# Summing the experts of four tiles on GpSimd over contiguous halves

## The chip, the cores and the metric

The kernel runs on all 8 cores of one Trainium2 chip. Each core computes one eighth of the output, and all run the same program. The time of a run is that of the slowest core, in microseconds (us). A core has TensorE (PE, matrix products), VectorE (DVE), ScalarE (ACT), GpSimd (POOL) and SyncE (SP, which starts transfers). Each engine works through its own queue in order, and the queues meet only at semaphores.

## The reference

The input x is 2 x 1024 x 128, in fp32. Four layers follow one another, each with a residual and a layer norm in front:

```python
x = x + attn_a(_layernorm(x))   # 8 heads, differential, causal softmax attention
x = x + ffn(_layernorm(x))      # 8 experts, one chosen for each token
x = x + attn_b(_layernorm(x))   # 2 heads of linear attention, then an MLP
x = x + ffn(_layernorm(x))

def ffn(x):                     # per token
    probs = softmax(x @ router_w + router_b)
    gate, idx = max(probs), argmax(probs)
    out_all = einsum('th,ehd->ted', x, expert_w) + expert_b
    return gate * out_all[idx]
```

The kernel computes all 8 experts for every token, multiplies each by a weight (the gate for the chosen expert, 0 for the others), and adds the eight products. This sum of eight is what the change is about.

## The kernel before

A core keeps one batch of 1024 tokens as 8 tiles of 128 tokens (partitions) by 128 features. It computes the first attention and the first expert layer for all 8 tiles, and the rest in full only for its own two tiles.

The first expert layer goes through the tiles n = 0 to 7. For each, TensorE makes the outputs of the 8 experts in two banks (`biases`, `experts`, L986 and L992). ScalarE copies them into the ring `EO`, which has two places, times the weights (`weigh`, L780, 8 instructions of 128x128), and waits first until the tile two before it has been summed. VectorE then runs `combine(n)`: one sum over the 8 experts, read with a stride of 128 elements (L1393, 1024 elements in, 128 out, into `ES`), and one add of that sum to the residual `X` (L1395).

The layer works in two halves of four tiles, as the second half of the first attention ends later. For the second half VectorE adds the projected attention (`start_later`, L1335 to L1342), takes statistics (L1200, L1203), gets rstd from GpSimd (`layer_rstd`, L485 and L486), normalises (L1208, in `norm_ffn`), and then computes the router's `logits(1)` (L1357 on) and the weights in `choose(1)` (to L1377, tile `WG`). GpSimd computes each rstd in two instructions, the second a power.

Interleaved with this, the second attention starts in pairs of tiles, placed by small tables of positions (two positions to a tile n). VectorE has `stats_pair(p)`, which waits until `X` of both tiles is there, `normalise_pair(p)` (L1208 again), `store_values(p)` (L1450) and `offsets(p)` (L1461 to L1467). GpSimd has `root_pair(p)`, which is `layer_rstd` for two tiles. TensorE has `transpose_pair(p)` (L823), `project_pair(p)` (L1035, L1040) and `feature_products(p)` (L1052, L1059). On VectorE `stats_pair(0)` stands at tile n = 2, `normalise_pair(0)` at n = 3, and `logits(1)` and `choose(1)` at n = 4. On TensorE `transpose_pair(0)` stands at n = 4, ahead of the experts of tile 4. Where TensorE would wait, `keep_busy` gives it a fixed number of products whose result nobody reads (L943).

GpSimd's queue in this part is short: rstd of the first half, a power for the last head (L604), rstd of the second half, and then the pairs.

Of the kernel before, what the change touches and what calls it, by code (L numbers as in the profile page):

```python
# [66 lines left out]
GT = 4  # L67
# [29 lines left out]
NE = 8  # L97
EH = NE // 2
RING = 2
# [15 lines left out]
ALU = mybir.AluOpType  # L115
# [64 lines left out]
for kind in "".join(ISSUE):  # L180
    n = seen.get(kind, 0)
# [6 lines left out]
def hybrid_kernel(nc, x_d, pick_d, wqT_d, wkT_d, wvT_d, woT_d, lam_d, bwq_d, bwk_d, bwv_d, bwo_d, omT_d,  # L188
                  w1_d, b1_d, w2_d, b2_d, gam_d, bet_d, rw_d, rb_d, ew_d, eb_d, out_d):
    ctx = ExitStack()  # L190
    with ctx:
        def sb(name, shape, dt=fp32):
            return ctx.enter_context(nc.sbuf_tensor(name, shape, dt))

        def sem(name):
            return ctx.enter_context(nc.semaphore(name))


        X = sb("X", [P, TB, D])
# [49 lines left out]
        def view(big, at, shape):  # L249

            n = 1
            for k in shape:
                n *= k
            flat = big[:, at:at + n]
            if len(shape) == 1:
                return flat
            names = "abcd"[:len(shape)]
            return flat.rearrange("p (" + " ".join(names) + ") -> p " + " ".join(names),
                                  **{c: k for c, k in zip(names[1:], shape[1:])})
# [22 lines left out]
        EO = view(arena, 6144, [RING, NE, D])  # L282
        ES = view(arena, 8192, [RING, D])
# [86 lines left out]
        ffn = [dict((n, sem(f"ffn{k}_{n}")) for n in (  # L370
            "var", "rstd", "xn", "xt", "xte", "lg", "sub", "exp", "w", "e", "m", "sum", "x")) for k in range(2)]
# [94 lines left out]
        def _(pool):  # L466
# [16 lines left out]
            def rsqrt(out, var, tmp, eps, done):  # L483

                link(pool.tensor_scalar(tmp, var, 1.0, eps, ALU.mult, ALU.add))  # L485
                pool.tensor_tensor(out, tmp, half_c[:, 0:1].broadcast_to(tmp.shape), ALU.pow).then_inc(done, 1)  # L486

            def layer_rstd(sems, g, tiles, eps=LN_EPS, var="var", done="rstd"):
                r = slice(tiles[0], tiles[-1] + 1)
                pool.wait_ge(sems[var], g + 1)  # L490
                rsqrt(rstd[:, r], mv[:, r, 1], ve[:, r], eps, sems[done])
# [110 lines left out]
            def root(k):  # L602
                pool.wait_ge(s_mv, k + 1)
                pool.tensor_tensor(MI[:, k, :], MV[:, k, :], half_c[:, :], ALU.pow).then_inc(s_root, 1)  # L604
# [24 lines left out]
                    scale_heads(n)  # L629
            layer_rstd(ffn[0], 0, range(0, GT))  # L630
            root(LAST)
            layer_rstd(ffn[0], 1, range(GT, TB))

            def features(t):

                pool.wait_ge(la["ex"], 4 * (t // 2 + 1))
                pool.tensor_scalar(KP[:, t, :, :].rearrange("p a b -> p (a b)"),
                                   EK[:, t, :, :].rearrange("p a b -> p (a b)"), FEAT_SCALE, FEAT_EPS,
                                   ALU.mult, ALU.add).then_inc(la["kp"], 1)
# [549 lines left out]
        def _(dve):  # L1189
            chain = [0]  # L1190

            def fence(ins):
                chain[0] += 1
                ins.then_inc(s_dve, 1)
                dve.wait_ge(s_dve, chain[0])
# [98 lines left out]
            def end_head(k, bank):  # L1294

                invert_sums(k, bank)
                divide(k, bank, s_ht)
                dve.wait_ge(s_ht, 1)
                dve.tensor_tensor(step_heads(k), map_heads(0), map_heads(1), ALU.add).then_inc(s_add, 1)
                dve.wait_ge(s_add, k + 1)  # L1300
                dve.tensor_tensor(by_tile(SQ), step_heads(k), step_heads(k), ALU.mult).then_inc(s_sq, 1)
                sum_squares(k)
                dve.wait_ge(s_hs, k + 1)
                dve.tensor_scalar(MV[:, k, :], MS[:, k, :], HEAD_GAIN ** -2 / VD, HEAD_GAIN ** -2 * ATT_EPS,  # L1304
                                  ALU.mult, ALU.add).then_inc(s_mv, 1)

            def scale_head(k):
                dve.wait_ge(s_root, k + 1)
                dve.tensor_tensor(step_heads(k), step_heads(k), head_roots(k), ALU.mult).then_inc(s_hn, 1)
# [35 lines left out]
            def ffn_dve(k, before_logits, pairs_dve):  # L1345
                f = ffn[k]
                ng, gt, t0, xbanks, lbanks, de = MOE[k]

                def b4(a):
                    return a.rearrange("p (t o) -> p t o", o=1).broadcast_to([P, gt, NE])  # L1350

                def logits(g):

                    dve.wait_ge(f["lg"], g + 1)
                    src = ps[:, lbanks[g], 0:gt * NE].rearrange("p (t e) -> p t e", t=gt)
                    lg = LG[:, g, 0:gt, :]
                    fence(dve.tensor_tensor(lg, src, rb[:, :].rearrange("p (o e) -> p o e", o=1).broadcast_to([P, gt, NE]),  # L1357
                                            ALU.add))
                    fence(dve.tensor_reduce(MX[:, 0, g, 0:gt], lg, AX.X, ALU.max))
                    dve.tensor_tensor(lg, lg, b4(MX[:, 0, g, 0:gt]), ALU.subtract).then_inc(f["sub"], 1)  # L1360

                def choose(g):


                    lg, le = LG[:, g, 0:gt, :], LE[:, g, 0:gt, :]
                    mx = [MX[:, n, g, 0:gt] for n in range(5)]
                    dve.wait_ge(f["exp"], g + 1)
                    dve.tensor_reduce(mx[1], le, AX.X, ALU.add)
                    fence(dve.tensor_reduce(mx[2], le, AX.X, ALU.max))
                    dve.reciprocal(mx[3], mx[1])  # L1370
                    fence(dve.tensor_tensor(lg, le, b4(mx[2]), ALU.is_ge))
                    dve.tensor_tensor(mx[3], mx[3], mx[2], ALU.mult)
                    fence(dve.tensor_tensor(lg, lg, rev[:, :].rearrange("p (o e) -> p o e", o=1).broadcast_to([P, gt, NE]),
                                            ALU.mult))
                    fence(dve.tensor_reduce(mx[4], lg, AX.X, ALU.max))
                    fence(dve.tensor_tensor(lg, lg, b4(mx[4]), ALU.is_equal))
                    dve.tensor_tensor(WG[:, g, 0:gt, :], lg, b4(mx[3]), ALU.mult).then_inc(f["w"], 1)  # L1377

                def weigh(n):

                    g, j = n // gt, n % gt
                    dve.wait_ge(f["w"], g + 1)
                    dve.wait_ge(f["e"], 2 * n + 1)
                    fence(dve.tensor_tensor(
                        EO[:, n % RING, 0:de, :], ps[:, 2 * (n % RING), :].rearrange("p (e d) -> p e d", e=EH),
                        WG[:, g, j, 0:de].rearrange("p (e o) -> p e o", o=1).broadcast_to([P, de, D]), ALU.mult))

                def combine(n):

                    g, j, t = n // gt, n % gt, t0 + n  # L1390
                    eo = EO[:, n % RING, :, :]
                    dve.wait_ge(f["m"], (NE - de) // EH * (n + 1))
                    dve.tensor_reduce(ES[:, n % RING, :], eo.rearrange("p e d -> p d e"), AX.X, ALU.add).then_inc(f["sum"], 1)  # L1393
                    dve.wait_ge(f["sum"], n + 1)
                    dve.tensor_tensor(X[:, t, :], ES[:, n % RING, :], X[:, t, :], ALU.add).then_inc(f["x"], 1)  # L1395

                before_logits()
                logits(0)
                choose(0)
                if k == 0:  # L1400
                    end_head(LAST, LAST_BANK)
                    scale_head(LAST)
                if de:
                    for n in range(RING):
                        weigh(n)
                for n in range(ng * gt):
                    if k == 0:
                        if n == RES_D:
                            start_later()
                        if n == NORM_AT:  # L1410
                            norm_ffn(0, 1, tiles_of(1))
                        if n == GATE_D:
                            logits(1)
                            choose(1)
                        pairs_dve(2 * n)
                        pairs_dve(2 * n + 1)
                    combine(n)

            def norm_ffn(k, g, tiles):
                f = ffn[k]  # L1420
                dve.wait_ge(f["var"], g + 1)
                dve.wait_ge(f["rstd"], g + 1)
                normalise(tiles, lambda t: FXN[:, t, :], lambda t: X[:, t, :], f["xn"])
# [12 lines left out]
            def start_later():  # L1436
                residual(1)
                pick_own()
                stats(tiles_of(1), lambda t: X[:, t, :], ffn[0]["var"])
# [151 lines left out]
```

## Time and profile before

| | us |
|---|---|
| time, median of 3 runs | 246.41 (245.75 to 246.55) |
| the profiled execution | 245.38 |
| its span on the slowest core (core 3) | 243.6 |
| spans of the 8 cores | 238.6 to 243.6 |
| TensorE busy | 191.9 (79%) |
| VectorE busy | 164.1 (67%) |
| ScalarE busy | 130.9 (54%) |
| GpSimd busy | 82.9 (34%) |
| VectorE's strided sums of experts (L1393), 10 in all | 19.0 |

The span goes from the first to the last instruction of a core, and the profiled execution's own time is 1.8 us longer. Busy shares are means over the whole span. The granted clock of TensorE is given as a share of 2.4 GHz: 1.00 is 2.4 GHz, 0.50 is 1.2 GHz. A row of a timeline can merge several instructions of one kind, then with their count.

### The profile page before, as it was taken

What the parts mean: (1) busy time and instruction counts of PE and PEld (TensorE: products, weight loads), DVE (VectorE), ACT (ScalarE), POOL (GpSimd) and SP (SyncE); (2) the same over time, 40 slices, a digit from 0 to 9 for tenths busy, and PEclk for the clock granted to TensorE, in tenths of its full rate; (3) what the DMA queues carried; (4) which work ended last, traced back from release to release, by engine and by line L of the source; (5) the groups of instructions that cost most, each with busy time, mean ns of one, the idle gap of its engine ahead of it and who ended that gap; (6) DMA issues with size and microseconds to landing.
All of it is one profiled execution on the core that took longest, in us unless ns stands there. A gap on an engine that the chain in (4) does not pass through costs nothing.

```text
span 243.6 us, 4130 instructions; the slowest of 8 cores (238.6 to 243.6 us)
## 1 busy us (share of the span) xinstructions
PE 191.9 (79%) x1489; PEld 94.9 (39%) x1489; DVE 164.1 (67%) x325; ACT 130.9 (54%) x319; POOL 82.9 (34%) x192
## 2 busy tenths in 40 slices
PE   7582445887899899889888878669899999986980
PEld 7341211232324433334232322335445447873630
DVE  3757679979999899999950110452898897443266
ACT  5047000626788887798878974213652974521231
POOL 6738560131114712673179553302030022101100
PEclk9889555579999999999999995877999999999996
DMA  5539920000000000000000000000000000000000
GB/s 132 141 111 250 211 49 3 0 1 4 4 2 4 1 3 1 3 2 5 1 1 4 1 3 0 0 1 0 3 1 0 0 0 0 3 1 0 3 0 22
DMA packets 7860, 5.91 MB, mean 24 GB/s; under 512 B 2104, under 2 KB 7360, under 8 KB 7840
## 3 DMA queue, kind: packets, MB, share of 16 engines
q1 hardware_dynamic: 6832, 4.53, 7.8%
q0 software_dynamic: 480, 0.86, 1.4%
q10 hardware_dynamic: 528, 0.26, 0.4%
q8 instruction: 12, 0.20, 0.3%
q14 instruction: 8, 0.07, 0.1%
HBM read 2.27 MB, written 0.13 MB: 10 GB/s over the span
## 4 chain that ended last, share of the span: by engine, by line
PE 38%; DVE 29%; ACT 10%; POOL 7%; issue 6%; SPq 4%; DMA 4%; POOLq 0%; DVEq 0%; ACTq 0%
DVE NP L1261 10%; PE ps L919 9%; PE ps L899 6%; ACT E L695 6%; DVE arena L1393 5%; SPq L397 4%; PE ps L872 3%; POOL arena L604 3%; PE ps L936 2%; PE ps L823 2%; DVE arena L1208 2%; PE ps L1059 2%; DMA X<-x 2%; DVE NM L1261 2%; DMA Qop<-arena 2%
## 5 line engine op out<-in xcount | busy, mean ns | idle before, releaser
L695 ACT ACTIVATE E<-ps 128x512 f32<-128x512 f32 (+2 forms) x160 | 80.0, 554 | 44.7 <-PE ps L899 43.8
L1261 DVE TENSOR_REDUCE NP<-ps 128x2 f32<-128x1024 f32 (+3 forms) x56 | 61.2, 1142 | 4.9 <-PE ps L872 2.6
L872 PE MATMUL ps<-Kop,Qop 64*128 64x512 bf16 (+3 forms) x192 | 33.3, 374 | 17.5 <-DMA Kop<-arena 6.4
L919 PE MATMUL ps<-E,Vu 128*32 128x512 f32 (+3 forms) x384 | 42.6, 523 | 0.4 <-POOL E L557 0.4
L899 PE MATMUL ps<-Qop,Kop 64*128 64x512 bf16 (+3 forms) x192 | 30.9, 346 | 8.5 <-ACT E L695 8.1
L557 POOL TENSOR_SCALAR_AFFINE_SELECT E<-E 128x512 f32<-128x512 f32 x32 | 20.3, 635 | 42.0 <-ACT E L695 42.0
L1261 DVE TENSOR_REDUCE NM<-ps 128x2 f32<-128x1024 f32 (+3 forms) x24 | 23.7, 1041 | 4.8 <-PE ps L879 4.6
L780 ACT ACTIVATE arena<-ps,WG 128x128 f32<-128x128 f32 x72 | 19.9, 394 | 9.8 <-PE ps L992 5.7
L872 PEld LDWEIGHTS ps<-Kop,Qop 64*128 64x128 bf16 x192 | 9.8, 98 | 34.2 <-DVE NP L1261 15.6
L899 PEld LDWEIGHTS ps<-Qop,Kop 64*128 64x128 bf16 x192 | 8.4, 95 | 35.3 <-ACT E L695 30.1
L992 PE MATMUL ps<-ew,arena 128*128 128x512 f32 x40 | 21.2, 653 | 0.0
L1393 DVE TENSOR_REDUCE arena<-arena 128x128 f32<-128x1024 f32 x10 | 19.0, 1898 | 0.1
L485 POOL TENSOR_SCALAR ve<-mv 128x2 f32<-128x2 f32 (+1 forms) x10 | 1.9, 194 | 45.9 <-DVE mv L1203 45.8
L604 POOL TENSOR_TENSOR arena<-arena,half_c 128x8 f32<-128x8 f32 x8 | 13.2, 1651 | 12.1 <-DVE arena L1304 11.5
L879 PEld LDWEIGHTS ps<-tri_keys,tri_rows 64*128 64x128 bf16 x256 | 12.6, 105 | 5.6 <-issue 2.2
L879 PE MATMUL ps<-tri_keys,tri_rows 64*128 64x64 bf16 x256 | 14.6, 205 | 0.0
L943 PE MATMUL ps<-Kop,identb 128*128 128x512 bf16 x53 | 13.2, 379 | 0.0
L823 PE MATMUL ps<-ident,arena 128*128 128x128 f32 x34 | 5.8, 282 | 8.0 <-DVE arena L1208 5.9
L919 PEld LDWEIGHTS ps<-E,Vu 128*32 128x32 f32 x384 | 8.0, 110 | 9.7 <-ACT E L695 5.0
L1280 DVE RECIPROCAL arena<-ps 128x16 f32<-128x16 f32 x8 | 2.1, 257 | 13.3 <-PE ps L936 13.0
L992 PEld LDWEIGHTS ps<-ew,arena 128*128 128x128 f32 x40 | 7.2, 202 | 8.6 <-issue 8.6
L1208 DVE TENSOR_SCALAR arena<-X,mv,rstd 128x128 f32<-128x128 f32 x26 | 7.4, 346 | 4.2 <-POOL rstd L486 4.2
(168 smaller groups left out, 262.6 us busy)
## 6 DMA issues: line engine op xcount, KB each, us to landing
Kop<-arena SPq DMA_DIRECT2D x12, 128.0 KB, 3.9
Qop<-arena POOLq DMA_DIRECT2D x6, 128.0 KB, 4.3
Qop<-arena SPq DMA_DIRECT2D x6, 128.0 KB, 3.9
w<-b_w SPq DMA_DIRECT2D x2, 256.0 KB, 3.9
ew<-f_ew SPq DMA_DIRECT2D x1, 512.0 KB, 5.9
X<-x SPq DMA_DIRECT2D x1, 256.0 KB, 5.0
X<-x ACTq DMA_DIRECT2D x1, 256.0 KB, 5.3
Qop<-MT SPq DMA_DIRECT2D x16, 6.0 KB
```

Source lines behind the costliest of these rows:

```text
L557: pool.affine_select(out=diag, in_=diag, compare_op=ALU.is_ge, fill=0.0, base=0, pattern=[[0, 2 * PAIR], [1, P]], channel_multiplier=-1).t ...
L604: pool.tensor_tensor(MI[:, k, :], MV[:, k, :], half_c[:, :], ALU.pow).then_inc(s_root, 1)
L695: act.activation(dst, src.rearrange("p (x q) -> p x q", x=len(heads)), ACT.Exp, scale=SCORE_SCALE).then_inc(s_exp, 1)
L780: last = act.activation(EO[:, n % RING, e, :], ps[:, b, e % EH * D:(e % EH + 1) * D], ACT.Copy, scale=WG[:, g, j, e:e + 1])
L872: last = pe.matmul(ps[:, first + h, j * width:(j + 1) * width], Qop[r, i // GT, PAIR * pair + x, i % GT * P:(i % GT + 1) * P], Kop[r, k0 / ...
L879: last = pe.matmul(ps[:, first + h, at:at + HALF], tri_rows[r, k, :], tri_keys[r, k, :], start=False, stop=k == 1)
L899: last = pe.matmul(ps[:, B_BANKS[(2 * m + h) % len(B_BANKS)], j * width:(j + 1) * width], Kop[r, kt // GT, PAIR * pair + x, kt % GT * P:(k ...
L919: last = pe.matmul(ps[col:col + 32, PV_BANK, W5 - width:W5], Vu[:, PAIR * STEPS[s][0] + x, kt, :], E[:, row % ESLOTS, 2 * x + h, W5 - widt ...
L943: pe.matmul(ps[:, bank, :], identb[:, :], Kop[:, 0, 0, :], start=True, stop=True)
L992: pe.matmul(ps[:, first + b, :], FXT[:, t * P:(t + 1) * P], ew[:, b * EH:(b + 1) * EH, :].rearrange("p e d -> p (e d)"), start=False, stop ...
L1261: dve.tensor_reduce(to[:, :, heads[0]:heads[-1] + 1, i % GT], ps[:, first:first + 2, 0:len(heads) * (k1 - k0)].rearrange("p h (x w) -> p h ...
L1393: dve.tensor_reduce(ES[:, n % RING, :], eo.rearrange("p e d -> p d e"), AX.X, ALU.add).then_inc(f["sum"], 1)
```

## The change

For tiles 0 to 3 of the first expert layer, GpSimd does what `combine` did. It has no strided sum: it adds experts 4 to 7 onto 0 to 3 (512 elements), then 2 and 3 onto 0 and 1 (256), then 1 to 0 into `ES` (128), and that to `X` (128). Each of the four waits for the one before. VectorE keeps `combine` for tiles 4 to 7 and for the second expert layer.

```diff
             layer_rstd(ffn[0], 0, range(0, GT))
             root(LAST)
+
+            def sum_experts(n):
+
+                f, eo, es = ffn[0], EO[:, n % RING, :, :], ES[:, n % RING, :]
+                pool.wait_ge(f["m"], (NE // EH) * (n + 1))
+                for half in (NE // 2, NE // 4):
+                    link(pool.tensor_tensor(eo[:, 0:half, :], eo[:, 0:half, :], eo[:, half:2 * half, :], ALU.add))
+                pool.tensor_tensor(es, eo[:, 0, :], eo[:, 1, :], ALU.add).then_inc(f["sum"], 1)
+                pool.wait_ge(f["sum"], n + 1)
+                pool.tensor_tensor(X[:, n, :], es, X[:, n, :], ALU.add).then_inc(f["x"], 1)
+
+            sum_experts(0)
             layer_rstd(ffn[0], 1, range(GT, TB))
+            for n in range(1, GT):
+                sum_experts(n)
...
                     eo = EO[:, n % RING, :, :]
+                    if k == 0 and n == GT:
+                        dve.wait_ge(f["x"], GT)
                     dve.wait_ge(f["m"], (NE - de) // EH * (n + 1))
...
-                    combine(n)
+                    if k or n >= GT:
+                        combine(n)
```

GpSimd's queue before, in the first expert layer: the power for the last head (L604), then rstd of the second half (width 4), then rstd of the pairs of the second attention (width 2).

```order
L604 TENSOR_TENSOR arena<-arena,half_c 128x8 [waits head_variances_ready]
L485 TENSOR_SCALAR ve<-mv 128x4 [waits ffn0_var]
L486 TENSOR_TENSOR rstd<-ve,half_c 128x4 [waits pool_chain]
L485 TENSOR_SCALAR ve<-mv 128x2 [waits la_var]
L486 TENSOR_TENSOR rstd<-ve,half_c 128x2 [waits pool_chain]
```

The same place now. `arena` holds `EO` and `ES`; the first three rows of a tile are its sum, L641 is the residual. Tile 1 is shown whole; tiles 2 and 3 follow it alike, in the place of the line of dots.

```order
L604 TENSOR_TENSOR arena<-arena,half_c 128x8 [waits head_variances_ready]
L638 TENSOR_TENSOR arena<-arena 128x512 [waits ffn0_m]
...
L485 TENSOR_SCALAR ve<-mv 128x4 [waits ffn0_var]
L486 TENSOR_TENSOR rstd<-ve,half_c 128x4 [waits pool_chain]
L638 TENSOR_TENSOR arena<-arena 128x512 [waits ffn0_m]
L638 TENSOR_TENSOR arena<-arena 128x256 [waits pool_chain]
L639 TENSOR_TENSOR arena<-arena 128x128 [waits pool_chain]
L641 TENSOR_TENSOR X<-arena,X 128x128 [waits ffn0_sum]
...
L485 TENSOR_SCALAR ve<-mv 128x2 [waits la_var]
L486 TENSOR_TENSOR rstd<-ve,half_c 128x2 [waits pool_chain]
```

Twelve instructions now stand between the rstd of the second half and the rstd of pair 0; there were none.

VectorE's queue before, from the statistics of pair 0 (L1200, L1203) over two combines and the normalisation of pair 0 to the first row of `logits(1)`:

```order
L1200 BN_STATS st<-X 128x6 [waits ffn0_x]
L1200 BN_STATS st<-X 128x6
L1203 BN_AGGR mv<-st 128x2 [waits vector_chain]
L1203 BN_AGGR mv<-st 128x2
L1393 TENSOR_REDUCE arena<-arena 128x128 [waits ffn0_m]
L1395 TENSOR_TENSOR X<-arena,X 128x128 [waits ffn0_sum]
L1208 TENSOR_SCALAR arena<-X,mv,rstd 128x128 [waits la_rstd,la_var]
L1208 TENSOR_SCALAR arena<-X,mv,rstd 128x128
L1393 TENSOR_REDUCE arena<-arena 128x128 [waits ffn0_m]
L1395 TENSOR_TENSOR X<-arena,X 128x128 [waits ffn0_sum]
L1357 TENSOR_TENSOR LG<-ps,rb 128x32 [waits ffn0_lg]
```

The same place now, where the lines stand 14 further down (L1214 is L1200 before, L1222 is L1208, L1371 is L1357):

```order
L1214 BN_STATS st<-X 128x6 [waits ffn0_x]
L1214 BN_STATS st<-X 128x6
L1217 BN_AGGR mv<-st 128x2 [waits vector_chain]
L1217 BN_AGGR mv<-st 128x2
L1222 TENSOR_SCALAR arena<-X,mv,rstd 128x128 [waits la_rstd,la_var]
L1222 TENSOR_SCALAR arena<-X,mv,rstd 128x128
L1371 TENSOR_TENSOR LG<-ps,rb 128x32 [waits ffn0_lg]
```

The combines are gone from between the rows; the waits of the others are the same, and `ffn0_x` now comes from GpSimd.

## Rows read from the trace of the kernel before

**Rows 1.** The page, part 1: busy us (share of the span) xinstructions.

```profile
PE 191.9 (79%) x1489; PEld 94.9 (39%) x1489; DVE 164.1 (67%) x325; ACT 130.9 (54%) x319; POOL 82.9 (34%) x192
```

**Rows 2.** Timeline of VectorE: start us, us, engine line op, [idle before <-releaser].

```profile
173.57 0.69 DVE L1335 TENSOR_TENSOR X<-ps,X 128x512 f32<-128x512 f32 x1 [0.44 <-PE ps L954]
...
176.54 1.89 DVE L1393 TENSOR_REDUCE arena<-arena 128x128 f32<-128x1024 f32 x1
...
178.68 1.11 DVE L1208 TENSOR_SCALAR arena<-X,mv,rstd 128x128 f32<-128x128 f32 x4
...
182.52 0.60 DVE L1208 TENSOR_SCALAR arena<-X,mv,rstd 128x128 f32<-128x128 f32 x2
...
185.16 0.18 DVE L1357 TENSOR_TENSOR LG<-ps,rb 128x32 f32<-128x32 f32 x1
...
192.21 0.68 DVE L1463 TENSOR_REDUCE RM<-ps 128x4 f32<-128x512 f32 x1
```

**Rows 3.** Timeline of GpSimd, from the last head's power to the rstd of pair 1.

```profile
169.03 1.64 POOL L604 TENSOR_TENSOR arena<-arena,half_c 128x8 f32<-128x8 f32 x1 [11.47 <-DVE arena L1304]
176.71 0.20 POOL L485 TENSOR_SCALAR ve<-mv 128x4 f32<-128x4 f32 x1 [6.05 <-DVE mv L1203]
176.99 1.01 POOL L486 TENSOR_TENSOR rstd<-ve,half_c 128x4 f32<-128x4 f32 x1
...
188.66 0.69 POOL L486 TENSOR_TENSOR rstd<-ve,half_c 128x2 f32<-128x2 f32 x1
```

**Rows 4.** Timeline of TensorE, from the router products of the second half.

```profile
182.59 0.95 PE L970 MATMUL ps<-rw,arena 128*128 128x8 f32 x8
183.40 0.42 PE L823 MATMUL ps<-ident,arena 128*128 128x128 f32 x2
...
186.46 0.67 PE L1035 MATMUL ps<-arena,bw 128*128 128x256 f32 x2 [0.20 <-ACT arena L735]
...
190.44 0.61 PE L1052 MATMUL ps<-hsum,arena 128*128 128x2 f32 x4 [0.42 <-ACT arena L742]
190.90 1.11 PE L1059 MATMUL ps<-om,arena 128*128 128x256 f32 x4
```

**Rows 5.** Operations by shape (count | busy, mean ns); then one with min/median/max, and a timeline row.

```profile
L557 POOL TENSOR_SCALAR_AFFINE_SELECT E<-E 128x512 f32<-128x512 f32 x32 | 20.3, 635 | 42.0 <-ACT E L695 42.0
L637 POOL TENSOR_SCALAR E<-E 128x256 f32<-128x256 f32 x7 | 2.9, 408 | 7.4 <-ACT E L754 7.1
L600 POOL TENSOR_TENSOR arena<-arena 128x128 f32<-128x128 f32 x7 | 2.8, 398 | 0.5
L545 POOL TENSOR_TENSOR MR<-NM,M 128x16 f32<-128x16 f32 x8 | 1.7, 217 | 0.7
...
L479 POOL MEMSET zero_c<- 128x1 f32 x1 | 0.1, 95 | 0.0
...
L1395 DVE TENSOR_TENSOR X<-arena,X x10: 291/292/345, 172.8 to 241.4; 128x128 f32<-128x128 f32 x10
...
197.83 0.91 POOL L637 TENSOR_SCALAR E<-E 128x256 f32<-128x256 f32 x2
```

**Rows 6.** Timeline of ScalarE: `weigh(3)`, then `copy_x(0, 1)`.

```profile
178.51 2.18 ACT L780 ACTIVATE arena<-ps,WG 128x128 f32<-128x128 f32 x8 [1.10 <-DVE arena L1393]
181.71 0.59 ACT L714 COPY arena<-ps 128x512 f32<-128x512 f32 x1 [1.01 <-PE ps L823]
```

**Rows 7.** TensorE on core 0, windows of core 0 and core 3 (PEclk is third from last).

```profile
156.99 1.09 PE L823 MATMUL ps<-ident,arena 128*128 128x128 f32 x4 [2.62 <-DVE arena L1208]
...
161.52 1.01 PE L986 MATMUL ps<-eb,ones 3*128 3x512 bf16 x2 [0.89 <-DVE LG L1360]
...
156.00:157.00 1.00, 0.01 (x1) 0.04 (x1) 1.00 (x5) 0.00 (x0) 0.00 (x0) 0.90 0.00 0
...
167.00:168.00 1.00, 1.00 (x4) 0.11 (x2) 0.90 (x4) 0.40 (x2) 0.00 (x0) 0.98 0.00 0
...
160.75:161.00 0.25, 0.25 (x4) 0.25 (x3) 0.00 (x0) 0.00 (x0) 0.00 (x0) 0.80 0.00 0
```

## The prediction

> **What bounds the kernel now.** I read the page's busy shares first [rows 1]: VectorE is busy 67% of the span, GpSimd 34%. That invites moving work to GpSimd, but it is an average over stages, so I read the stage of the change by itself: VectorE's timeline from 173 to 193 us [rows 2]. There VectorE has hardly a gap: combine(1) starts at 176.54, the first expert layer's later half is normalised from 178.68, pair 0 of the linear attention from 182.52, logits(1) run from 185.16, and at 192.21 it reads the features of pair 0 (L1463). Each combine is one strided sum of 1.89 us and one add of 0.29 us [rows 2, 5], 2.2 us together, and four of them (tiles 0 to 3) stand ahead of logits(1). So VectorE bounds this stretch, and 4 x 2.2 = 8.8 us leave it.
>
> The second thing to read is who VectorE depends on. GpSimd gives it every rstd: 0.28 us from the first instruction to the second, then 0.69 us for a pair (0.97 together), 1.01 for four tiles [rows 3]. Today GpSimd has stood idle for 6 us when the variances of the later half come at 176.7, so it answers at once. TensorE's timeline [rows 4] shows the third party: its router products end at 183.54 and the transposes of pair 0 start at 183.40, in order ahead of the experts of tile 4.
>
> **The change: what it removes.** Four combines of 2.2 us on VectorE. combine(0) lay in a hole: after it VectorE went on only at 173.57, when the second projection had come, so its removal gives nothing. combine(1) lay between the variances and the normalisation: VectorE can start the latter when rstd is there, 178.00 + 0.1, instead of 178.68, a gain of 0.6 us, hidden at once, since TensorE runs fixed filler products until 181 us. combine(2) and combine(3) would give 4.4 us up to logits(1), but logits(1) can't start before the router products at 183.54 [rows 4]; against 185.16 that is 1.6 us at most, if nothing else came in between.
>
> **What it adds.** Sixteen GpSimd instructions, each waiting for the one before. GpSimd's add of 128x128 takes 398 ns [rows 5]. No row shows 256 or 512 elements with two inputs. Bounds: between 16 elements (217 ns) and 128 (398) lie 1.62 ns per element, giving 0.61 and 1.02 us; in full proportion to 398 ns (3.1 ns per element) they are 0.80 and 1.59. Below even the first lie the operations with one input, 408 ns for 256 and 635 for 512. Taking the fixed part as the 95 ns of a one-element memset gives 2.3 ns per element of the 128; I take 2.0, between 1.62 and 2.3, beyond the first 128: 0.65 and 1.17 us. The gap between two chained instructions is 0.08 us (176.71 + 0.20 to 176.99) [rows 3]. A tile is then 1.17 + 0.65 + 0.40 + 0.40 + 4 x 0.08 = 2.94 us (2.75 and 3.51 by the bounds, 2.17 by the one-input rows). That is longer than VectorE's 2.2.
>
> The row of 398 ns for 128 elements speaks against cheap adds. The Trainium skill (GPSIMD Engine Reference, section 3.1) says the same: an add with two inputs costs about 2.6 cycles per element there, 4497 ns for 2048. Estimated from that page through the 398 ns, a tile would be 3.0 us, and the sum below 0.2 us more.
>
> **What it moves, and where it hurts.** GpSimd's queue is in order. sum_experts(0) stands behind the roots of the last head (169.03, 1.64 us) and ends near 173.7, before the variances of the later half at 176.7: free. The rstd of that half comes at 178.00 as before. Then sum_experts(1), (2), (3) stand in one row, and only behind them root_pair(0), for which VectorE's normalise_pair(0) waits, and behind that on VectorE stand logits(1), choose(1) and everything later. Step by step:
> - GpSimd is free at 178.08. Three tiles: 3 x 2.94 = 8.8, to 186.90. Their inputs are in time: ScalarE's weigh(3) waits for the sum of tile 1 (180.5 instead of 178.43) and goes to 182.7 [rows 6], before sum_experts(3) starts at 183.96.
> - VectorE gets X of tiles 0 and 1 at 181.0 and has the variances of pair 0 at 181.8, but root_pair(0) runs from 186.90 to 187.87. normalise_pair(0) starts at 187.98 instead of 182.52.
> - logits(1) follow when its 0.60 us are over, at 188.6 instead of 185.16: 3.4 us late, and the weights of tiles 4 to 7 with them.
> - TensorE is hit harder. copy_x(0, 1) stands behind weigh(3) on ScalarE, 1 us late, so the router products end at 184.4. Then TensorE waits for pair 0, to 188.6 instead of 183.40. It sits idle 4.2 us. From the transposes to the end of the feature products of pair 0 (L1059, 190.90 + 1.11 = 192.01) it had 8.61 us, 0.62 of them gaps [rows 4]: 7.99 now, to 196.6. VectorE's maximum L1463 read them at 192.21; now 196.7. That is 4.5 us late, and it outweighs the 3.4, as store_values(0) and the maxima wait for TensorE.
> - The clock. On core 0 TensorE's longest hole in this part was 2.62 us before 156.99; the granted clock fell in it (mean 0.90 of the microsecond 156 to 157) and was at 1.2 GHz until 167.0 (0.98 of the next microsecond), 5.5 us after products began to come densely at 161.52. On core 3 it fell at about 160.9 [rows 7]. A hole of 4.2 us should do no less. Then the first 5.5 us from 188.6 on go at half clock and do 2.7 us of the 8 us of work: 2.7 us more. 4.5 + 2.7 = 7.2.
>
> Behind this point both kernels have the same instructions in the same order, and TensorE and VectorE work hand in hand almost without gaps, so nothing is regained. What VectorE saved (8.8 us) turns into waiting.
>
> The sum: the profiled execution took 245.38 us (span 243.6, 1.8 around it), plus 7.2 is 252.6. The median of the runs is 246.41, 1.0 above the profiled one; against that the forecast is **253.6 us**.
>
> A second look at contention: VectorE's four normalisations (1.11 us together, 178.1 to 179.2) will meet sum_experts(1). Of VectorE's ten adds to X nine took about 292 ns and one 345, the one that ran beside the two GpSimd operations at 197.83 [rows 5]: 0.05 us each. The Trainium skill (SBUF — State Buffer, "Who interferes with whom") has a VectorE operation with two inputs, or in a two-port mode, and a GpSimd operation block each other for a whole instruction; by that GpSimd could be up to 1.1 us later here. I leave it out of the sum.
>
> **Rivals.**
> - *The clock holds.* As above without the last term: 245.38 + 4.5 + 1.0 = 250.9. For it: on core 3 full clock outlasted a hole of the same kind and fell only at 160.9. Against it: 4.2 us is longer than the hole in which it fell on core 0.
> - *GpSimd's adds are slower than I take them* (full proportion, 3.51 us per tile, or blocked by VectorE): 3 x 0.57 = 1.7 more, 255.3.
> - *GpSimd is out of the way (faster).* One mechanism: root_pair(0) comes before TensorE and VectorE ask for it. VectorE would then start logits(1) at 183.6, 1.6 us early; the features of pair 0 would come at 183.40 + 7.99 = 191.4, 0.7 us before VectorE reads them now, and this lesser one decides: 245.7. It needs rstd of pair 0 by 184.5 for logits, (184.5 - 0.97 - 178.08) / 3 = 1.8 us per tile, and by 182.65 for TensorE, 1.2 us per tile. The one-input rows alone give 2.17, so no row supports it; only that GpSimd's recorded spans are rough does.
> - *The gain and the wait cancel.* Between 1.2 and about 1.5 us per tile: 246.4. Nothing speaks for it but the same roughness.
>
> **How the numbers follow.** Forecast (queue wait and half clock) 0.62; clock holds 0.18; slower adds 0.11; faster 0.05; no change 0.04. What this measurement can tell from no change is about 0.3% (0.7 us). So faster 0.05, same 0.04, slower 0.91. The range: the clock rival with the cheapest adds that rows allow (2.17 us per tile, 2.3 less) is 248.6, and the slow adds give 255.3; I take 249.0 to 255.5.
>
> **What would show it.** In the changed profile: sum_experts(1) to (3) back to back on GpSimd, about 2.9 us each, with an add over 512 elements of 1.0 to 1.6 us; root_pair(0) right behind them near 187; VectorE waiting about 6 us for that rstd, ahead of normalise_pair(0); TensorE idle about 4 us ahead of the transposes of pair 0, and a granted clock of 0.5 in the slice after it. VectorE's busy time lower by 8.8 us, GpSimd's higher by some 10.5. The forecast is wrong if the row of pair 0's rstd comes before 184 us, if an add over 512 elements takes under 0.6 us, or if TensorE's products of tile 4 run at full clock.

## The result, and the profile after

The changed kernel takes 253.73 us (median of 4 runs, 252.79 to 254.07), the kernel before 246.08 beside it (245.65 to 246.55). The ratio is 1.030, 95% interval 1.027 to 1.034: slower by 7.6 us. The profiled execution took 253.40 us, 8.0 more than the one before; its slowest core is core 5, with a span of 251.7. In some executions the cores of one die run longer at a lower clock; every ratio in this document leaves these out, the medians count them, and the profile of experiment 6 is of such an execution.

The page of the changed kernel, parts 1 and 2 (against [rows 1]). VectorE has 5 us less to do and not 8.8, GpSimd 11.5 more:

```profile
PE 199.3 (79%) x1489; PEld 98.0 (39%) x1489; DVE 159.0 (63%) x317; ACT 131.7 (52%) x319; POOL 94.4 (38%) x208
...
PEclk9889555589999999999999977568587999999998
```

GpSimd's timeline on core 5 (start us, us, engine line op; against [rows 3]):

```profile
169.40 1.64 POOL L604 TENSOR_TENSOR arena<-arena,half_c 128x8 f32<-128x8 f32 x1 [12.52 <-DVE arena L1318]
171.00 2.07 POOL L638 TENSOR_TENSOR arena<-arena 128x512 f32<-128x512 f32 x2
173.15 0.46 POOL L639 TENSOR_TENSOR arena<-arena 128x128 f32<-128x128 f32 x1
...
178.69 1.02 POOL L486 TENSOR_TENSOR rstd<-ve,half_c 128x4 f32<-128x4 f32 x1
179.68 2.06 POOL L638 TENSOR_TENSOR arena<-arena 128x512 f32<-128x512 f32 x2
...
182.76 2.07 POOL L638 TENSOR_TENSOR arena<-arena 128x512 f32<-128x512 f32 x2
...
185.86 2.07 POOL L638 TENSOR_TENSOR arena<-arena 128x512 f32<-128x512 f32 x2
...
189.08 0.19 POOL L485 TENSOR_SCALAR ve<-mv 128x2 f32<-128x2 f32 x1
189.35 0.71 POOL L486 TENSOR_TENSOR rstd<-ve,half_c 128x2 f32<-128x2 f32 x1
```

The three tiles start 3.08 and 3.10 us apart, and the rstd of pair 0 comes only behind them. VectorE on the same core (against [rows 2]; L1222 is L1208 before, L1371 is L1357, L1480 is L1463):

```profile
171.07 1.34 DVE L1323 TENSOR_TENSOR arena<-arena 128x128 f32<-128x128 f32 x1 [1.75 <-POOL arena L604]
...
179.81 3.08 DVE L1222 TENSOR_SCALAR arena<-X,mv,rstd 128x128 f32<-128x128 f32 x4 [1.49 <-POOL rstd L486]
...
190.17 0.60 DVE L1222 TENSOR_SCALAR arena<-X,mv,rstd 128x128 f32<-128x128 f32 x2 [6.56 <-POOL rstd L486]
190.69 0.18 DVE L1371 TENSOR_TENSOR LG<-ps,rb 128x32 f32<-128x32 f32 x1
...
200.03 0.69 DVE L1480 TENSOR_REDUCE RM<-ps 128x4 f32<-128x512 f32 x1 [0.53 <-PE ps L1073]
```

Two things are to be seen. The wait of 6.56 us for the rstd of pair 0 is the one forecast. But two operations are long that nobody touched: the scaling of the last head (L1323 now, L1309 before) took 0.29 us before and now 1.34, and the four normalisations 1.11 and now 3.08. The scaling before, on core 3:

```profile
170.69 0.29 DVE L1309 TENSOR_TENSOR arena<-arena 128x128 f32<-128x128 f32 x1 [1.75 <-POOL arena L604]
```

Each now stands beside an L638 of GpSimd that began just before it. If VectorE stands blocked there (experiments 2, 6 and 9 test it), this is 3 us of recorded "busy" time without work, and most of why its busy sum fell so little.

TensorE's timeline on core 3 (against [rows 4]):

```profile
187.39 0.69 PE L837 MATMUL ps<-ident,arena 128*128 128x128 f32 x2 [4.70 <-DVE arena L1222]
188.01 1.03 PE L1000 MATMUL ps<-eb,ones 3*128 3x512 bf16 x2
188.97 3.78 PE L1006 MATMUL ps<-ew,arena 128*128 128x512 f32 x4
```

Its windows of one microsecond (PEclk is third from last):

```profile
186.00:187.00 1.00, 0.00 (x0) 0.00 (x0) 0.27 (x2) 0.00 (x0) 0.62 (x1) 0.54 0.00 0
...
192.00:193.00 1.00, 1.00 (x3) 0.42 (x3) 0.00 (x0) 0.52 (x3) 0.00 (x0) 0.55 0.00 0
```

The hole is there (4.70 us, to 187.39), and the clock falls in it at about 186.1 and is back at about 192.9: the windows' means of 0.54 and 0.55 are almost wholly at half speed. The experts of tile 4 take 3.78 us instead of 1.98. On cores 0, 2, 4, 5 and 6 it went another way: the clock fell earlier, on core 5 at about 174.5, behind the long scaling, so that TensorE was itself late and its hole ahead of pair 0 only 0.97 us. A second fall followed on each of these cores, behind the transposes of pair 0 on core 5 (about 191.6). Core 5, timeline:

```profile
172.46 0.66 PE L837 MATMUL ps<-ident,arena 128*128 128x128 f32 x4 [1.49 <-DVE arena L1323]
...
176.12 3.78 PE L1006 MATMUL ps<-ew,arena 128*128 128x512 f32 x4
...
190.83 0.44 PE L837 MATMUL ps<-ident,arena 128*128 128x128 f32 x2 [0.97 <-DVE arena L1222]
```

and the window of core 5 in which the clock first fell:

```profile
174.00:175.00 1.00, 1.00 (x8) 0.93 (x7) 0.00 (x0) 1.00 (x6) 0.14 (x1) 0.77 0.09 16
```

**A clock for comparing cores.** Cores come to this stage at different times. So I count from the end of the last head's power (L604, R = 169.40 + 1.64 = 171.04 on core 5) to the first row of logits(1), to the first maximum of pair 0, and to the end of the span. Before the change these are 14.5, 21.5 and 72.9 us on all eight cores within 0.1. Behind the first maximum nothing differs: 51.4 us to the end before, 51.5 after (core 3, 51.7 on core 5). All that the change did lies in front of it. All three distances, for every kernel of this study, in us:

| kernel | time | logits(1) | first maximum | end |
|---|---|---|---|---|
| before | 246.1 | 14.5 | 21.5 | 72.9 |
| changed | 253.7 | 19.4 to 19.9 | 28.8 to 30.9 | 80.4 to 82.5 |
| rstd of pair 0 behind tile 1 | 250.1 | 15.4 (18.8 on two cores) | 24.4 to 26.2 | 75.6 to 77.8 |
| tile 0 behind the scaling | 252.0 | 18.3 (20.6 on one) | 28.4 to 28.9 (31.1) | 80.0 to 80.6 (82.6) |
| both, and tile 1 behind the normalisation | 249.9 | 15.7 to 15.9 | 25.1 to 26.1 | 76.6 to 77.7 |
| without the two wide adds | 244.9 | 13.15 (14.8 on one) | 20.7 (22.4) | 72.3 (74.0) |
| VectorE adds halves | 243.6 | 13.7 (16.0 on one) | 20.6 (22.9) | 71.1 to 71.6 (73.5) |
| before, and one idle add | 251.1 | 15.5 or 18.8 | 22.6 or 26.2 | 74.0 or 77.8 |
| tile 0 behind the scaling, and filler | 251.8 | 18.3 (20.6 on one) | 26.0 (28.3) | 77.6 (79.9) |
| only tile 3 on GpSimd | 245.0 | 12.9 | 20.5 | 71.9 to 72.5 |
| changed, tile 1 behind the normalisation | 255.5 | 20.7 to 21.3 | 31.7 to 31.8 | 83.2 to 83.4 |
| VectorE halves, tile 3 on GpSimd | 244.4 | 12.9 (15.2 on one) | 20.3 (22.6) | 70.8 (73.2) |

The time also holds what lies ahead of R, which varies by up to 8.5 us between the cores of one execution. So the distances tell kernels apart better than the medians do. Where one core is given apart, its clock was still at half speed when the stage began; the two cores of the third row lost it at the last head.

### The profile page after: what moved, and what is told of

It reads as the page before. It is cut to its first block, busy times and chain, and to the rows that moved or that the text cites. A ratio compares the mean times of both kernels' runs of the same rounds, so it can differ in the third digit from the quotient of the medians.

```text
span 251.7 us, 4139 instructions; the slowest of 8 cores (247.1 to 251.7 us)
## 1 busy us (share of the span) xinstructions
PE 199.3 (79%) x1489; PEld 98.0 (39%) x1489; DVE 159.0 (63%) x317; ACT 131.7 (52%) x319; POOL 94.4 (38%) x208
## 4 chain that ended last, share of the span: by engine, by line
PE 40%; DVE 25%; POOL 11%; ACT 8%; issue 6%; SPq 4%; DMA 4%; POOLq 0%; DVEq 0%; ACTq 0%
DVE NP L1275 10%; PE ps L933 8%; PE ps L913 6%; ACT E L709 6%; SPq L397 4%; PE ps L1006 4%; PE ps L886 3%; POOL arena L604 3%; PE ps L837 2%; POOL arena L638 2%; PE ps L950 2%; DVE arena L1409 2%; PE ps L1073 2%; DMA Qop<-arena 2%; DVE NM L1275 2%
## 5 line engine op out<-in xcount | busy, mean ns | idle before, releaser
L913 PE MATMUL ps<-Qop,Kop 64*128 64x512 bf16 (+3 forms) x192 | 30.9, 347 | 8.6 <-ACT E L709 8.1
L557 POOL TENSOR_SCALAR_AFFINE_SELECT E<-E 128x512 f32<-128x512 f32 x32 | 20.3, 635 | 41.5 <-ACT E L709 41.5
L794 ACT ACTIVATE arena<-ps,WG 128x128 f32<-128x128 f32 x72 | 20.3, 382 | 15.0 <-PE ps L1006 13.4
L1006 PE MATMUL ps<-ew,arena 128*128 128x512 f32 x40 | 26.2, 788 | 0.0
L604 POOL TENSOR_TENSOR arena<-arena,half_c 128x8 f32<-128x8 f32 x8 | 13.2, 1651 | 13.1 <-DVE arena L1318 12.5
L1222 DVE TENSOR_SCALAR arena<-X,mv,rstd 128x128 f32<-128x128 f32 x26 | 9.4, 421 | 11.4 <-POOL rstd L486 11.4
L1006 PEld LDWEIGHTS ps<-ew,arena 128*128 128x128 f32 x40 | 8.7, 243 | 11.1 <-issue 11.1
L1409 DVE TENSOR_REDUCE arena<-arena 128x128 f32<-128x1024 f32 x6 | 11.4, 1896 | 0.1
L596 POOL TENSOR_TENSOR arena<-arena 128x128 f32<-128x128 f32 x7 | 3.2, 457 | 19.7 <-DVE arena L1300 19.7
```

The source lines that it names most:

```text
L557: pool.affine_select(out=diag, in_=diag, compare_op=ALU.is_ge, fill=0.0, base=0, pattern=[[0, 2 * PAIR], [1, P]], channel_multiplier=-1).t ...
L794: last = act.activation(EO[:, n % RING, e, :], ps[:, b, e % EH * D:(e % EH + 1) * D], ACT.Copy, scale=WG[:, g, j, e:e + 1])
L913: last = pe.matmul(ps[:, B_BANKS[(2 * m + h) % len(B_BANKS)], j * width:(j + 1) * width], Kop[r, kt // GT, PAIR * pair + x, kt % GT * P:(k ...
L1006: pe.matmul(ps[:, first + b, :], FXT[:, t * P:(t + 1) * P], ew[:, b * EH:(b + 1) * EH, :].rearrange("p e d -> p (e d)"), start=False, stop ...
```

## The experiments

Theory Q: the three tiles in GpSimd's queue ahead of the rstd of pair 0 cost the time. Theory L: GpSimd's long adds block VectorE's operations that begin beside them. Theory C: TensorE's holes make its clock fall, and that adds to both. The edits are cut to their main lines.

**1. The rstd of pair 0 behind tile 1.**

```diff
             layer_rstd(ffn[0], 1, range(GT, TB))
-            for n in range(1, GT):
-                sum_experts(n)
+            sum_experts(1)
+            root_pair(0)
+            sum_experts(2)
+            sum_experts(3)
```

> The changed kernel, with GpSimd's rstd of pair 0 put behind tile 1 instead of behind tile 3. Theory of the queue (three tiles of 3.09 us stand ahead of the rstd of pair 0 and are most of the 7.65 us): VectorE's wait ahead of pair 0, 6.6 us now, falls under 2 us on every core, and the time falls by 4 us or more, under 250 us, except for what tiles 2 and 3 now come late: they end some 1.9 us later, and stats_pair(1) on VectorE waits for them. Theory of blocking and clock (the long GpSimd adds hold up VectorE at the last head and at the normalisation, and TensorE's clock falls for it at about 174 us): on the cores whose clock fell there TensorE is busy until 189.7 anyway, so logits(1) gain only 0.8 us there, and the time stays at 251.5 us or more.

250.13 us, ratio to before 1.021 (1.015 to 1.026), where the changed kernel has 1.030: some 3 us of the 7.6 are back (3.6 by the medians, 2.4 by the ratios). Neither expected time came out exactly, under 250 by Q and 251.5 or more by L with C, but VectorE's wait for the rstd of pair 0 fell to 1.18 us, and Q holds for the greater part. On the six cores whose clock did not fall at the last head, logits(1) come 4 us earlier than in the changed kernel; on the two where it fell only about 0.6 to 1, as expected by L with C. Core 0, whose clock did not fall in this stage, shows what is left without the clock (VectorE's timeline):

```profile
183.38 2.01 DVE L1224 TENSOR_SCALAR arena<-X,mv,rstd 128x128 f32<-128x128 f32 x2 [1.18 <-POOL rstd L486]
185.32 0.18 DVE L1373 TENSOR_TENSOR LG<-ps,rb 128x32 f32<-128x32 f32 x1
185.53 0.19 DVE L1375 TENSOR_REDUCE MX<-LG 128x4 f32<-128x32 f32 x1
...
186.65 1.00 DVE L1387 TENSOR_TENSOR LG<-LE,MX 128x32 f32<-128x32 f32 x1
187.68 0.16 DVE L1388 TENSOR_TENSOR MX<-MX 128x4 f32<-128x4 f32 x1
187.76 0.72 DVE L1389 TENSOR_TENSOR LG<-LG,rev 128x32 f32<-128x32 f32 x1
```

Now tiles 2 and 3 run beside VectorE's work. The normalisation of pair 0 takes 2.01 us instead of 0.60, and in choose(1) operations of 0.16 and 0.18 us take 1.00 and 0.72. Reductions beside them keep their 0.19 us.

**2. Tile 0 behind the scaling of the last head.**

```diff
+            pool.wait_ge(s_hn, LAST + 1)
             sum_experts(0)
```

> The changed kernel, with one more wait on GpSimd: the sum of tile 0 starts only when VectorE has scaled the last head. Blocking theory: VectorE's scaling of the last head takes 0.29 us again and not 1.34, TensorE's hole ahead of the transposes of the second half closes from 1.0 to 1.6 us to about 0.25, the clock no longer falls at 174 us on five of the eight cores, and the time falls by 1.0 to 1.5 us, to about 252.4 us. Queue theory alone: the scaling may be short again, but the time is set by the three tiles ahead of the rstd of pair 0, and it changes by no more than that 1.05 us. If the 1.34 us is not from GpSimd's add, nothing changes (253.7).

252.0 us, ratio 1.029 (1.021 to 1.036), which is not told apart from the changed kernel's 1.030; the trace tells more. The scaling is 0.29 us on all cores, the clock fell behind it on none, and logits(1) come at 18.3 instead of 19.4: the 1.05 us. L holds for this place, and the gain is no more than Q alone allows, since the early fall of the clock was hidden behind the wait for GpSimd.

**3. Both, and tile 1 behind the normalisation** (the two edits above, and `pool.wait_ge(ffn[0]["xn"], 2)` ahead of tile 1).

> The changed kernel with three edits of order: the sum of tile 0 waits for the last head's scaling, the sum of tile 1 waits for the normalisation of the second half (so that neither meets VectorE), and the rstd of pair 0 stands behind tile 1. Queue and blocking together: scaling 0.29 us, normalisation of four tiles 1.1 us, logits(1) about where they were before the change (13.7 us after the last head's power against 14.5), but X of tile 3 comes only some 19.3 us after that power, where VectorE asks for it at 16.2; combine(4) starts about 2.2 us late. Time about 248.5 us, slower than before still, as four tiles of 3.1 us are more than GpSimd has time for. If the adds on GpSimd were free but for queue and blocking, 246 us or less.

249.88 us, ratio 1.018 (1.011 to 1.026), where 248.5 was expected. The two long operations are short again (0.29 and 1.12 us), but the time is not told apart from experiment 1. The blocked time only moved: GpSimd has four tiles of 3.1 us to do between the last head and stats_pair(1), and with tile 1 out of the way of one normalisation, tiles 2 and 3 meet the next one and choose(1) (2.01, 1.00 and 0.72 us again).

**4. Without the two wide adds.** The output then holds experts 0 and 1 only for the first four tiles.

```diff
-                for half in (NE // 2, NE // 4):
-                    link(pool.tensor_tensor(eo[:, 0:half, :], eo[:, 0:half, :], eo[:, half:2 * half, :], ALU.add))
```

> The changed kernel without its two wide adds (512 and 256 elements) on GpSimd: the first four tiles get the sum of experts 0 and 1 only, so the output is not the reference's. Order and waits are those of the changed kernel. A tile costs GpSimd about 1.06 us instead of 3.09. Queue theory: the rstd of pair 0 comes about 11.6 us after the last head's power, as before the change, and the kernel is as fast as before or a little faster (the rival of the prediction, 245.2 to 246.1 us). If something else than the length of the adds costs the time (semaphores, the order of the waits), it stays above 249 us.

244.86 us, ratio 0.999 (0.994 to 1.003). The end is 0.6 us nearer than before. So the order and the waits cost nothing by themselves; the length of the adds does. This is also the rival "out of the way", and its size: at one microsecond per tile the change would have been worth 0.6 us, as TensorE is next (0.7 in the forecast).

**5. VectorE adds the halves itself**, for all tiles; GpSimd as before.

```diff
-                    dve.tensor_reduce(ES[:, n % RING, :], eo.rearrange("p e d -> p d e"), AX.X, ALU.add).then_inc(f["sum"], 1)
+                    for half in (NE // 2, NE // 4):
+                        fence(dve.tensor_tensor(eo[:, 0:half, :], eo[:, 0:half, :], eo[:, half:2 * half, :], ALU.add))
+                    dve.tensor_tensor(ES[:, n % RING, :], eo[:, 0, :], eo[:, 1, :], ALU.add).then_inc(f["sum"], 1)
```

> The kernel before, where VectorE itself adds the halves (512, 256, 128 elements) in place of its strided sum, for all tiles of both expert layers; GpSimd as before. From rows of VectorE's adds (0.69 us for 512 elements, 0.42 for 256, 0.29 for 128) a tile costs 1.40 us and two short gaps instead of 1.90, some 0.45 us less. If VectorE bounds the stretch that the change meant to relieve: 3 tiles in the way up to logits(1) give at most 1.6 us there, tiles 4 to 7 and the two of the last layer give 0.2 to 0.45 us each; together 1.5 to 3.0 us faster than before, 243 to 244.6 us. If TensorE is right behind VectorE everywhere, only the last two tiles count: about 0.9 us, 245.2 us.

243.61 us, ratio 0.987 (0.982 to 0.992): the fastest kernel here. To the end it is 1.3 to 1.8 us nearer than before. The groups of its trace:

```profile
L1394 DVE TENSOR_TENSOR arena<-arena 128x512 f32<-128x512 f32 (+1 forms) x20 | 11.0, 552 | 0.5
L1395 DVE TENSOR_TENSOR arena<-arena 128x128 f32<-128x128 f32 x10 | 2.9, 292 | 0.3
```

(11.0 + 2.9) / 10 = 1.4 us per tile instead of 1.9. The idea of contiguous halves was good; the engine was not. But here the blocking goes the other way. VectorE's wide add begins first, and GpSimd's two steps of the rstd take 0.54 and 1.19 us instead of 0.20 and 1.01, so that VectorE waits 0.32 us for them. VectorE and GpSimd, core 0:

```profile
172.29 1.12 DVE L1394 TENSOR_TENSOR arena<-arena 128x512 f32<-128x512 f32 x2
174.38 1.12 DVE L1208 TENSOR_SCALAR arena<-X,mv,rstd 128x128 f32<-128x128 f32 x4 [0.32 <-POOL rstd L486]
...
172.46 0.54 POOL L485 TENSOR_SCALAR ve<-mv 128x4 f32<-128x4 f32 x1 [6.05 <-DVE mv L1203]
173.09 1.19 POOL L486 TENSOR_TENSOR rstd<-ve,half_c 128x4 f32<-128x4 f32 x1
```

**6. The kernel before, and one add on GpSimd that nobody waits for**, 512 elements of a scratch tile (filled with ones at the start of the kernel).

```diff
             root(LAST)
+            pool.wait_ge(s_scr, 1)
+            pool.tensor_tensor(scr[:, 0, :], scr[:, 0, :], scr[:, 1, :], ALU.add).then_inc(s_scr, 1)
```

> The kernel before with one added instruction: behind the last head's power GpSimd adds 512 elements of a scratch tile that nobody reads. Nothing waits for it. Blocking theory: VectorE's scaling of the last head starts 0.07 us behind this add and takes about 1.34 us instead of 0.29, the transposes of the second half come 1.05 us later, TensorE's hole ahead of them grows to over 1 us, and the kernel is 1.0 to 1.3 us slower (247.2 us), more on cores where the clock falls in it. If the long scaling in the changed kernel came from the data or ring EO, it stays at 0.29 us and the time at 246.1.

251.14 us, ratio 1.016 (1.009 to 1.022): one add of no use costs about 4 us, where 1.0 to 1.3 was expected, and more on cores whose clock falls. On four cores it cost 1.1 us to the end, on four others 4.9. Core 0, one of the first kind, GpSimd's timeline:

```profile
167.96 1.26 POOL L636 TENSOR_TENSOR scr<-scr 128x512 f32<-128x512 f32 x1
```

and VectorE's:

```profile
168.03 1.34 DVE L1314 TENSOR_TENSOR arena<-arena 128x128 f32<-128x128 f32 x1 [1.75 <-POOL arena L607]
```

and core 1, one of the second, TensorE:

```profile
169.25 0.66 PE L828 MATMUL ps<-ident,arena 128*128 128x128 f32 x4 [1.64 <-DVE arena L1314]
170.59 1.69 PE L959 MATMUL ps<-wT,arena 128*128 128x128 f32 x8 [0.68 <-ACT arena L712]
172.21 1.03 PE L991 MATMUL ps<-eb,ones 3*128 3x512 bf16 x2
173.17 3.78 PE L997 MATMUL ps<-ew,arena 128*128 128x512 f32 x4
```

L is shown by itself: other data, no one waiting, and the same 1.34 us. Engines meet not only at semaphores, as said at the start, but here too, where neither waits for the other's result. And C with it: on cores 1, 4, 5 and 7 the hole ahead of the transposes was 1.46 to 1.66 us, and the clock fell; on cores 0, 2, 3 and 6 it was 1.10 to 1.27 us, and the clock held. A second hole of 0.7 us followed on both kinds. So 1.05 us of blocking cost 4.9 us or 1.1. Cores 4 and 7 of experiment 1 show the same fall (77.8 to the end there too). The same split runs through the changed kernel and experiments 1, 6 and 9, the 32 cores on which the scaling was long: the clock fell behind it on all 17 with a hole of 1.38 to 1.66 us, and on none of the 15 with one of 0.97 to 1.30.

**7. Experiment 2 and 20 filler products** (`keep_busy(7, 20)` behind `head_router(0, 1)`) on TensorE ahead of pair 0.

> The changed kernel with the wait of the earlier run (the sum of tile 0 starts behind the last head's scaling) and 20 more filler products (0.22 us each, 4.3 us) on TensorE between the router products of the second half and the transposes of pair 0, where it has a hole of 4.7 us. Clock theory: the granted clock stays at 2.4 GHz there, the way from logits(1) to VectorE's first maximum of pair 0 falls from 10.2 to 10.6 us to about 8.5, and the time falls by 1.6 to 2.0 us against that earlier run (252.0), to about 250.2. If the clock matters little, the time stays at 252, or rises by what the filler is too long.

251.83 us (four runs from 250.1 to 257.7, too far apart for a ratio). The median doesn't tell; the trace does. The clock falls on no core in this stage, the way from logits(1) to the first maximum is 7.7 us on all of them (8.5 expected), where experiment 2 had 10.1 to 10.6, and the end is 2.3 to 2.9 us nearer on the same core. TensorE's timeline, core 0:

```profile
184.75 4.48 PE L958 MATMUL ps<-Kop,identb 128*128 128x512 bf16 x20
189.62 0.44 PE L838 MATMUL ps<-ident,arena 128*128 128x128 f32 x2 [0.40 <-DVE arena L1224]
190.00 0.60 PE L1001 MATMUL ps<-eb,ones 3*128 3x512 bf16 x2
190.53 1.98 PE L1007 MATMUL ps<-ew,arena 128*128 128x512 f32 x4
```

**8. Only tile 3 on GpSimd**, behind the rstd and the normalisation of pair 0; tiles 0 to 2 stay on VectorE.

```diff
+            root_pair(0)
+            pool.wait_ge(la["xn"], 1)
+            sum_experts(3)
```

> The kernel before, with only tile 3 summed on GpSimd, behind the rstd of pair 0 and behind the normalisation of pair 0 on VectorE; tiles 0 to 2 stay on VectorE. Queue theory: nothing that VectorE waits for stands behind the sum, which ends 16 us after the last head's power, before stats_pair(1) asks at 16.9; logits(1) come up to 1.6 us earlier, and the time is 245.0 to 245.5, 0.7 to 1.1 us faster than before. Blocking theory: the adds of 512 and 256 elements run beside choose(1), whose operations with two inputs in SBUF wait for them; what logits(1) gained is lost there, and the time is 245.8 to 247 us.

244.96 us, ratio 0.994 (0.989 to 0.998); the end 0.4 to 1.0 us nearer. Q's forecast. Blocking is seen too, but small (0.48 instead of 0.19 us, 0.41 instead of 0.16 in choose(1)).

**9. The changed kernel, with tile 1 behind the normalisation** (`pool.wait_ge(ffn[0]["xn"], 2)` ahead of tile 1).

> The changed kernel, where the sum of tile 1 on GpSimd also waits until VectorE has normalised the second half (four instructions that take 3.09 us beside GpSimd's adds, 1.1 us alone). If those 2 us are hidden, because VectorE then waits for GpSimd's rstd of pair 0 anyway, the normalisation is 1.1 us again and VectorE's next wait 2 us longer, while GpSimd starts its three tiles 1.3 us later: logits(1) come 1.3 us later than in the changed kernel and the time rises to about 255. If the 2 us are on the path, the time falls by about 1 us, to 252.7.

255.47 us, ratio 1.041 (1.035 to 1.047), 1.7 us above the changed kernel. The normalisation is 1.1 us again. So its 2 us of blocking were hidden, and the 1.3 us that GpSimd starts later come through: on the two cores without the early fall logits(1) come at 20.7 instead of 19.4.

**10. VectorE adds halves, and tile 3 on GpSimd.**

> Two earlier runs in one: VectorE adds halves (as in the run at 243.6) and tile 3 alone is summed on GpSimd behind the normalisation of pair 0 (as in the run at 245.0). Both earlier runs read the features of pair 0 20.55 us after the last head's power, where TensorE is the one waited for. If TensorE bounds from there, the two don't add up: that reading stays at 20.5, and the time at 243.3 to 243.9. If VectorE still bounds, they add: 242.5 or less.

244.37 us, ratio 0.994 (0.990 to 0.998). To the end it is 0.3 us nearer than experiment 5, by the median not faster. The first maximum comes at 20.3, where 20.5 was expected if TensorE bounds. The two gains don't add up, as expected where TensorE is next: VectorE waits for the router products (0.85 us) and for pair 0 (0.46 us).

```profile
183.47 0.19 DVE L1371 TENSOR_TENSOR LG<-ps,rb 128x32 f32<-128x32 f32 x1 [0.85 <-PE ps L984]
...
190.82 0.69 DVE L1482 TENSOR_REDUCE RM<-ps 128x4 f32<-128x512 f32 x1 [0.46 <-PE ps L1073]
```

## Why the prediction was right, and where it was not

The time, the direction and the main mechanism came out; that the sum came out so close is luck, as two errors met. The forecast added 7.2 us to a median of 246.41; measured were 7.65 on a median of 246.08 beside it, and this lower base hid a further 0.3 of the difference.

- *What is removed:* as forecast, nothing regained. The 8.8 us left VectorE; 3 came back as blocked time, the rest became waiting.
- *A tile on GpSimd, 2.94 us:* it took 3.09. The adds of 512 and 256 elements took 1.26 and 0.73 us (forecast 1.17 and 0.65), those of 128 took 0.46, not 0.40. The 398 ns of [rows 5] is a square, one tile read twice; GpSimd's adds of two different tiles took 457 ns already before. The estimate by the Trainium skill (GPSIMD Engine Reference, section 3.1), 3.0 us, was nearer, and the trace agrees with it: 3.09. Three tiles: 0.45 us more.
- *Blocking, left out of the sum:* this step failed. It named the place that doesn't count and took the wrong row for its size. The place that counts is the last head: both engines are released by the same power, GpSimd's add begins 0.07 us ahead of VectorE's scaling, and this costs 1.05 us on the path (experiments 2 and 6). The other place, the four normalisations, cost VectorE 2 us, hidden (experiment 9). The row of 345 ns met only the last 0.2 us of a GpSimd operation (198.53, against the end of 197.83 + 0.91). The Trainium skill (SBUF — State Buffer, "Who interferes with whom") states that a VectorE operation with two inputs in SBUF, or in a two-port mode, and a GpSimd operation that reads block each other for the whole instruction, whichever began first; the traces here agree in both directions (VectorE's scaling 1.34 us instead of 0.29, ending 0.15 us behind the add; GpSimd's 0.54 instead of 0.20 in experiment 5). Applied to the last head, the rule would have put about 1 us in the sum.
- *logits(1) 3.4 us late:* 4.9 on core 3, which is 3.4 + 1.05 + 0.45.
- *The clock, 2.7 us:* on core 3 the way from logits(1) to the first maximum was 10.3 us, without the fall 7.7 (experiment 7): 2.6 us. Four of the five cores with the early fall lost less there (9.3 on core 5), the second fall coming later; core 6 lost more (10.9).
- *TensorE's own part, 1.1 us* (4.5 - 3.4): 0.65 (7.7 against 7.05 before). Here the forecast was too high, with the idle gaps of [rows 4] read as the only ones.
- *The sum:* 4.9 + 0.65 + 2.6 = 8.15 to the first maximum of core 3, 8.3 to its end, against 7.2. On core 5, the slowest, it was 7.7 to the end: 5.2 to logits(1), 2.3 from there to the first maximum, as the clock fell only after the transposes of pair 0 and was back at 195, and 0.3 behind (rounded each). So 1.05 of blocking and 0.45 of longer adds were missing, and on the core that set the time the clock and TensorE's part were 1.5 too high. That made a measured 7.65 look like the 7.2 of the forecast.
- *Rivals:* the clock did not hold (it fell once or twice on each core); the adds were not in full proportion. "Out of the way" was tested by itself: 0.6 us faster.

## What to carry to other kernels

Before work goes to an engine with idle time, look at what stands behind it in that engine's queue: here twelve instructions came ahead of a rstd of 1.0 us that two engines were waiting for. Look next at what begins at the same moment on VectorE, for a GpSimd operation of 1 us can hold an operation of 0.3 us for its whole length, and the profile shows this as busy time. And try the better algorithm on the engine that has the work already: halves in place of a strided sum brought the end 1.3 to 1.8 us nearer there (1.3% by the ratio), though they in turn held up GpSimd's rstd by 0.5 us.

## What the runs showed of the hardware

- The one of VectorE and GpSimd that began first held up the other. GpSimd's adds began first in the changed kernel: one scaling and four normalisations beside them took 1.34 and 3.08 us in place of 0.29 and 1.11, while GpSimd's two wide adds together took 2.06 to 2.10 us beside VectorE's work or without it. Small reductions of VectorE beside them kept their 0.19 us (experiment 1). Where VectorE's add of 512 elements began 0.17 us ahead (experiment 5), GpSimd's small operation took 0.54 us in place of 0.20.
- The same delay of TensorE cost 1.1 or 4.9 us in experiment 6, on cores with one program: the granted clock fell to 0.50 where the hole was 1.46 to 1.66 us and held at 1.00 where it was 1.10 to 1.27.
- The strided sum of 8 x 128 elements costs VectorE 1.9 us, three contiguous adds of the same data 1.4.
